# Queries' stage of a two-layer attention and FFN kernel: GpSimd's subtractions and the query and key loads move

### What does this kernel compute?

```
x  = x + ff_out ; z = layernorm(x)                 # rows of the first layer's FFN, added and normalised
q  = z @ Wq.T + bq                                 # queries of the second attention
k  = ctx @ Wk.T + bk                               # keys: computed two stages earlier, lie in DRAM
scores = q k^T * DK**-0.5 + attn_mask + spatial_bias[b, h] + directional_bias
probs = softmax(scores); out = probs @ v
```

### What was edited?

- In the queries' stage GpSimd subtracts one array (head 0, `READY = 1`) in place of four, and waits before it until DVE has finished all eight `lo` splits (`s_lo` at 8).
- In the attention stage GpSimd's loop begins at head 1 in place of head 4: 63 subtractions in place of 60.
- SP's twelve key loads of the first two pairs of heads stand at the beginning, behind the M loads, and not between the stores.
- SP's eight query loads of these pairs go in two groups of four: behind product 3's stores, and behind product 5's (both pairs stood behind products 3 and 4 before).
- `load_two` is now two functions, so that the attention stage issues a pair's four query loads before its six key loads; before, each head's queries and keys stood together.

```diff
+READY = 1
@@ load_two
+    def load_two_queries(self, eng, QS, q, slot, pair, sem):
+        quarter = AUX // 2
+        for j in range(2):
+            rows = QS[2 * pair + j].rearrange("d r s -> (d r) s")
+            low, high = j * AUX, j * AUX + quarter
+            eng.dma_start(q[low:low + quarter, slot, j, :].bitcast(F32), rows).then_inc(sem, 16)
+            eng.dma_start(q[high:high + quarter, slot, j, :].bitcast(F32), rows).then_inc(sem, 16)
+    def load_two_keys(self, eng, KS, k, slot, pair, sem):
...
+    def load_two(self, eng, QS, KS, q, k, slot, pair, sem):
+        self.load_two_queries(eng, QS, q, slot, pair, sem)
+        self.load_two_keys(eng, KS, k, slot, pair, sem)
@@ attention_turned, gpsimd
-                        for i in range(4, NBH):
+                        for i in range(READY, NBH):
@@ queries, sync
                     for n in range(4):
                         eng.dma_start(self.M[:, n], side[n]).then_inc(self.s_f[n], 16)
+                    for pair in range(2):
+                        self.load_two_keys(eng, KS, self.k2, pair, pair, self.s_qk[pair])
...
-                        if n in (3, 4):
-                            self.load_two(eng, QS, KS, self.q2, self.k2, n - 3, n - 3, self.s_qk[n - 3])
+                        if n in (3, 5):
+                            pair = (n - 3) // 2
+                            self.load_two_queries(eng, QS, self.q2, pair, pair, self.s_qk[pair])
@@ queries, gpsimd
+                    eng.wait_ge(s_lo, NQ)
                     eng.wait_ge(self.s_c[0], 16)
-                    for n in range(4):
+                    for n in range(READY):
```

More of the change, by code:

```diff
@@ L479, in load_third @@
         eng.dma_start(k[rows, slot].bitcast(F32), KS[heads][:, :, 1 - part].rearrange("h d s -> d h s")).then_inc(sem, 16)
-    def load_two(self, eng, QS, KS, q, k, slot, pair, sem):
+    def load_two_queries(self, eng, QS, q, slot, pair, sem):
[6 more added lines that the diff above has]
+    def load_two_keys(self, eng, KS, k, slot, pair, sem):
         quarter = AUX // 2
@@ L485, in load_two @@
             head = 2 * pair + j
-            rows = QS[head].rearrange("d r s -> (d r) s")
             low, high = j * AUX, j * AUX + quarter
-            eng.dma_start(q[low:low + quarter, slot, j, :].bitcast(F32), rows).then_inc(sem, 16)
-            eng.dma_start(q[high:high + quarter, slot, j, :].bitcast(F32), rows).then_inc(sem, 16)
             eng.dma_start(k[low:low + quarter, slot, :].bitcast(F32), KS[head].rearrange("d r s -> (d r) s")).then_inc(sem, 16)
```

### What does the profiler show before the change?

The page is one execution under the profiler, slowest core; times in us unless marked ns, Lnnn a source line. Parts: engine busy times, 40 slices in busy tenths (PEclk is TensorE's granted clock), DMA queues, the critical chain, the costliest instruction groups (busy, mean ns, idle before and its releaser), DMA issues. The chain is left out here.

```text
span 1771.1 us, 24324 instructions
## 1 busy us (share of the span) xinstructions
PE 1546.2 (87%) x8312; PEld 1027.2 (58%) x8312; DVE 1123.2 (63%) x2778; ACT 812.1 (46%) x1301; POOL 456.7 (26%) x249
## 2 busy tenths in 40 slices
PE   6799999978999996599926789899988999999993
PEld 3566666565544444399914555555663556677772
DVE  6699999766877849356576788788742540122223
ACT  1388888721566662222215677778522221211110
POOL 0000000021000000311141899999312144111111
PEclk9999999999999998799967999999979999999997
DMA  7755643115443304667544979988160002144434
GB/s 253 251 160 160 177 131 90 40 37 190 103 118 100 102 27 149 229 218 250 190 178 159 303 265 308 278 309 288 68 215 0 0 33 93 50 159 152 152 110 157
DMA packets 142088, 276.68 MB, mean 156 GB/s; under 512 B 25616, under 2 KB 70160, under 8 KB 132624
## 3 DMA queue, kind: packets, MB, share of 16 engines
q1 hardware_dynamic: 134720, 258.99, 45.1%
q0 software_dynamic: 5136, 14.06, 2.2%
q10 hardware_dynamic: 2112, 2.10, 0.4%
HBM read 215.37 MB, written 59.69 MB: 155 GB/s over the span
## 5 line engine op out<-in xcount | busy, mean ns | idle before, releaser
L691 DVE CUSTOM_DVE_ANT_0 X<-pS,M 128x512 f32<-128x512 f32 x512 | 340.7, 689 | 59.0 <-POOL M L618 39.8
L641 PE MATMUL pT<-ident,X 128*128 128x128 f32 x2048 | 307.5, 274 | 1.8 <-ACT PT L727 1.8
L632 PE MATMUL pS<-k,q 65*128 65x512 f32 (+1 forms) x512 | 255.1, 498 | 61.6 <-DVE mx L691 36.8
L618 POOL TENSOR_TENSOR M<-C,M 128x2048 f32<-128x2048 f32 x60 | 272.6, 4582 | 53.1 <-DMA M<-in_fside_Bx16xSxS 52.9
L641 PEld LDWEIGHTS pT<-ident,X 128*128 128x128 f32 x2048 | 255.4, 141 | 41.9 <-ACT X L719 3.6
L632 PEld LDWEIGHTS pS<-k,q 65*128 65x128 f32 (+1 forms) x512 | 98.5, 192 | 181.4 <-DVE mx L691 104.9
L498 PE MATMUL pO<-PT,V 128*17 128x512 f32 x1536 | 201.5, 600 | 1.0 <-ACT OT L912 1.0
L885 DVE TENSOR_REDUCE nm<-pS 128x1 fp32r<-128x512 f32 x256 | 163.5, 685 | 39.9 <-PE pS L827 29.3
L719 ACT ACTIVATE X<-X,nm 128x512 f32<-128x512 f32 x256 | 164.0, 712 | 28.0 <-DVE nm L697 28.0
L719 ACT ACTIVATE X<-X,mx 128x512 f32<-128x512 f32 x256 | 164.9, 716 | 4.9 <-DVE mx L691 4.6
L704 DVE COPY PT<-pT 128x1024 f32<-128x1024 f32 x128 | 156.1, 1219 | 6.7 <-PE pT L641 6.7
(11 more groups left out here) (303 smaller groups left out, 2151.1 us busy)
## 6 DMA issues: line engine op xcount, KB each, us to landing
M<-in_fside_Bx16xSxS SPq DMA_DIRECT2D x64, 1024.0 KB, 7.5
w<-in_L_ffn_ew SPq DMA_DIRECT2D x48, 512.0 KB, 5.6
w<-in_L_ffn_W SPq DMA_DIRECT2D x23, 1024.0 KB, 5.4
q<-q_stacks SPq DMA_DIRECT2D x192, 64.0 KB, 3.2
M<-mask SPq DMA_DIRECT2D x16, 512.0 KB, 3.7
k<-k_stacks SPq DMA_DIRECT2D x128, 64.0 KB, 3.0
xs<-top_in SPq DMA_DIRECT2D x51, 128.5 KB, 2.2
k_stacks<-hi SPq DMA_DIRECT2D x24, 256.0 KB, 2.5
```

Of the source, the lines that this page charges most:

```text
L618: eng.tensor_tensor(M[:, slot], C[:, b % 2], M[:, slot], ALU.subtract).then_inc(s_m, 1)
L632: eng.matmul(pS[:, qt % 2, :], of, by, start=True, stop=True).then_inc(s_s, 1)
L641: ins = eng.transpose(pT[:, kt, qt * P:(qt + 1) * P], X[:, t % 3, qt, kt * P:(kt + 1) * P], self.ident[:])
L691: eng.tensor_tensor_reduce(X[:, i % 3, qt, :], pS[:, qt % 2, :], M[:, slot, qt, :], 2.0 if mask is None else 1.0, HIGHEST if mask is None ...
```

### How long did it take before?

| what | value |
|---|---|
| median of three runs | 1768.8 us |
| the profiled execution: device time | 1772.92 us |
| its span, first to last instruction | 1771.1 us |
| its TensorE clock, mean granted share | 0.952 |
| PE, DVE, ACT, POOL busy over the span | 87%, 63%, 46%, 26% |
| queries' stage | 897.8 to 958.9 us |
| its attention stage | from 958.9 us; DVE's last block of scores begins at 1258.5 us |

### Faster or slower?

Run time went down by 1.3%.

The change took 1752.59 us (median of four runs) against 1771.06 us for the kernel before on the same chip. The ratio estimated from the runs is 0.9871, 95% interval 0.9840 to 0.9903; the quotient of the two medians is 0.9896. Repeated on two other chips it gave 0.9897 (0.9860 to 0.9934) and 0.9843 (0.9808 to 0.9877). So it is 1.0 to 1.6% faster; the forecast of 1750.3 us was a ratio of 0.9895. Between the two medians lie 18.5 us, as forecast; that it fits so closely is luck, as the three chips' ratios differ by 2.6 to 5.4 parts in a thousand, 5 to 10 us.

A forecast was written before the change was run, and what follows sets the result against it. PE and GpSimd were close to full in the attention stage; in the queries' stage DVE was held up, then SP's queue. -19.3 + 0.8 = -18.5 us from 1768.8 gave 1750.3 us, range 1745 to 1763.

The forecast's parts named there:

- DVE's 14.68 us come back, 0.4 is lost at the second product: Queries' stage: DVE no longer waits for GpSimd's subtractions; last `lo` ends at 934.4 us in place of 948.70.
- The one subtraction in the open ends the stage, SP is done before: Queries' stage: GpSimd ends at 939.0, after SP's last landing; next stage starts at 939.6, -19.3 us.
- The key loads cost nothing: Queries' stage: key loads ahead of the stores fill SP's idle time, all issued by about 910 us; 0.
- Three more subtractions cost 0.8 us: Attention stage: GpSimd's later heads leave 0.8 us of delay by head 5; bounds 13.7 and -2.
- T: Start of the attention stage, 958.92 us in the kernel before; head 5 was forecast to begin about 23 us after.
- The fall of PE's clock at head 5 may not come: Attention stage: PE's slow score blocks behind its idle 3.76 us may not come; in the bound of -2 us.
- The clearing of pO costs 0: Attention stage's start: DVE's PSUM clearing (L679) isn't held by GpSimd's subtraction beside it; 0, otherwise +4.1 us.
- The rival in which GpSimd is the bound: Attention stage: the three subtractions come out whole at its end, +13.7, total 1763.2 us; chance 0.08.
- The ring: Attention stage's four arrays: with one ready, lead never returns, wait w for each of 30 pairs, -18.5 + 30w; chance 0.05.

The follow-up runs named there:

- second profile of before: The kernel before, unchanged, profiled once more: queries' stage 61.1 us, attention stage 307.2 us (314.1 in its first profile).
- READY = 0: The change with no subtraction in the queries' stage and all 64 in the attention stage: ratio 0.9899 to the kernel before.
- GpSimd quarters: The change with two heads' subtractions in the queries' stage, each cut in four and begun at the last Z, beside `lo` splits: 0.9869, again 0.9864.

### Why was the prediction right, step by step?

- *DVE's 14.68 us come back, 0.4 is lost at the second product.* `lo` waited 0.36 us there, and the last one ended at 934.43 for a forecast 934.4. Four subtractions out of DVE's way stretch no tensor_scalar, one in its way stretches one: the cause is shown.
- *The one subtraction in the open ends the stage, SP is done before.* 939.07 for 939.0; SP's landing at 937.5, in the forecast 937.4 to 938.8. Next stage from 939.39 for 939.6: -19.5 us for -19.3.
- *The key loads cost nothing.* All were issued by 909.96 (forecast about 910), the first store at 918.75. The fit is in part luck: the key loads took 7.1 us for 6.3, the nine loads ahead of them 5.0 for 5.9.
- *Three more subtractions cost 0.8 us.* This term was mis-sized: about 2 (309.1 to 310.8 against 306.9 to 308.9). The mechanism held as far as it was worked out: head 5 began at T + 22.7 (forecast 23) and GpSimd's thirteenth subtraction in the stage at T + 55.4, where the second profile of before (T at 960.99) has head 13 at T + 54.9, so it was half a microsecond late. The rest comes later, in waits for M that the forecast let pass: 2.80 and 1.91 us in the change, at most 1.55 behind that point in that profile. At the end GpSimd's last subtraction is 2.1 us late (T + 292.6 for T + 290.5), and so is the stage (309.3 for 307.2). Why the waits are longer was not tried.
- *The fall of PE's clock at head 5 may not come* (the lower bound of -2). It didn't in any of the seven profiles with one array or none ready (granted clock 1.00 from 20 to 40 us into the attention stage), and it did in all six with two or four (0.83 to 0.91). But no gain came of it: GpSimd ends the stage, and the change's stage is longer, not shorter.
- *The clearing of pO costs 0.* Shown, now beside a subtraction that reads.

The rival in which GpSimd is the bound had the bound right and the price wrong. GpSimd ends the stage in every profile, and its start counts, as `READY = 0` showed. But three subtractions, 13.4 us, mostly filled time in which it had waited: 17.8 us of waits from T on in the second profile of before, 6.5 in the change, which leaves the 2.1. The ring did not fail (DVE's waits in the change's attention stage: total, times, longest):

```profile
DVE X L703 <- POOL M L630: 38.8, 47, 3.3
```

Before they were 39.8 us.

In the first pair of profiles the sum of the two stages is 24.2 us smaller and the whole span 20.1. The 4 us between lie in the last stages, at the end of the shared experts' products (PE's timeline, before and then the change, and a stretch of the change with its clock third from the end):

```profile
1489.02 20.99 PE L1873 MATMUL py<-w,g 128*128 128x256 f32 x96 [3.22 <-issue]
```

```profile
1467.38 22.50 PE L1889 MATMUL py<-w,g 128*128 128x256 f32 x96 [6.01 <-ACT common L1922]
```

```profile
1466.00:1471.00 5.00, 3.62 (x10) 2.98 (x11) 0.00 (x0) 0.65 (x2) 0.00 (x0) 0.55 0.47 132
```

PE stood 6.0 us for 3.2, and the stretch around the end of that wait, 1466 to 1471 us, has a mean granted clock of 0.55, so nearly all of it was at 1.2 GHz. No instruction of the change stands there, and the wait differs between profiles of one kernel: 6.01, 6.29 and 2.69 us in the change's three, 3.22 and 4.21 in before's two. Whether the change makes the long one more frequent is not shown. Outside the two stages the span is 1396 and 1401 us in before's two profiles and 1400, 1406 and 1395 in the change's three, so a single pair of profiles tells the gain of the whole only to within several us.

### What carries over to other kernels?

An engine whose instructions grow longer in one place, at the same shape, may be waiting in them: compare the minimum and maximum of one line before looking for idle time. Work that was put early to be out of the way can hold the critical engine; here moving it later, to an engine's idle stretch in the next stage, gave 14 us and cost 2. Read what a stage is worth from more than one profile where the clock moves: the two profiles of the kernel before differ by 7 us in a stage that no edit had touched.

### What did the runs show of the hardware?

A DVE tensor_scalar of 128x4, 0.17 us, took 2.77 us beside one GpSimd subtraction of two SBUF arrays, and ended with it; one of 128x256 took up to 4.58 us beside four. A DVE subtraction of two SBUF arrays beside GpSimd quarters stretched both, 1.09 to 1.91 us and 1.26 to a median of 1.96. GpSimd can be the one that is held: its first subtraction of before, begun beside DVE's sums of two SBUF arrays (L1523, 911.28 to 912.70), took 5.55 us for 4.54, and those sums kept their length. DVE's joins of PSUM with M (L691) took 0.69 us with a subtraction beside them and without one, and its clearing of PSUM 485 ns either way. The Trainium skill (SBUF - State Buffer, Who interferes with whom) says that DVE and GpSimd share a pair of SBUF ports, that in a two-port mode of DVE whoever issues first holds it for the whole instruction and the other blocks, that a DVE instruction with two SBUF inputs contends with a GpSimd instruction that reads SBUF, and that one with at most one SBUF input outside those modes does not. The traces agree, with these numbers; that the tensor_scalars ran in a two-port mode is not to be seen in them.

The times of one kernel tend to go with the mean granted clock of the execution, and which of the two follows the other is not shown: the change's six runs on one chip ran from 1749.5 us at 0.955 to 1763.7 at 0.948, and the kernel before on that chip from 1771.1 at 0.953 to 1788.2 at 0.942.
